# Ranks by pairs of experts, expert 0's rows in halves, and three experts looked up ahead

## The edit

Ranks go by pairs of experts (k = 0 to 3) and not by groups of four. For expert 0, `find_rows` is done in two halves, and `lookup` and `b_ro` count halves for all experts. Three experts are looked up ahead (`LOOK = 3`), each of the others after an even half of the products. The gathered rows of the next expert are turned after the odd half's first product, which is before the second product of the even half. Two operations that spread the threshold are one.

```diff
@@ -53,7 +53,7 @@
...
-LOOK = 5
+LOOK = 3
@@ -784,31 +783,33 @@
...
-            def prefixes(g):
-
+            def prefixes(k):
+
+                g, m = k // 2, k % 2
                 if g:
                     pe.wait_ge(b_ch, 2)
                 for w, ready in enumerate((b_eq, b_gt)):
-                    for e in range(g * HE, (g + 1) * HE):
+                    for e in range(2 * k, 2 * k + 2):
...
-                        if e % 2:
-                            last.then_inc(b_px, 1)
-
-            def ranks_before_columns(g):
-
-                pe.wait_ge(b_to, 4 * g + 4)
-                if g:
+                    last.then_inc(b_px, 1)
+
+            def ranks_before_columns(k):
+
+                pe.wait_ge(b_to, 2 * k + 2)
+                pe.wait_ge(b_fr, k)
+                if k >= 2:
                     pe.wait_ge(b_ta, 2)
...
                 last.then_inc(b_pf, 1)
@@ -832,26 +833,31 @@
                 pe.wait_ge(b_ta, 1 + e // 2)
                 pe.wait_ge(b_be, e + 1)
                 if e >= 1:
-                    pe.wait_ge(b_ro, e)
+                    pe.wait_ge(b_ro, 2 * e)
                 if e >= LOOK:
-                    pe.wait_ge(c_ve, e - LOOK + 2)
-                    pe.wait_ge(c_gT, 2 * (e - LOOK + 2))
+                    pe.wait_ge(c_ve, e - LOOK + 1)
+                    pe.wait_ge(c_gT, 2 * (e - LOOK + 1))
                 for c in range(CH):
                     for b in range(BLK):
                         last = pe.matmul(looked_up(e)[c // 4][:, (c % 4) * 96:(c % 4) * 96 + TW],
                                          begun[:, e % 2, b, c * 128:(c + 1) * 128], table[:, e, b, :],
                                          start=(b == 0), stop=(b == BLK - 1))
-                last.then_inc(b_lo, 1)
+                    if c % 4 == 3:
+                        last.then_inc(b_lo, 1)
 
             prefixes(0)
             ranks_before_columns(0)
+            prefixes(1)
             prefix_changes(0)
             lookup(0)
+            ranks_before_columns(1)
             prefix_changes(1)
-            prefixes(1)
-            ranks_before_columns(1)
+            prefixes(2)
+            ranks_before_columns(2)
             lookup(1)
+            prefixes(3)
             prefix_changes(2)
+            ranks_before_columns(3)
             prefix_changes(3)
             for e in range(2, LOOK):
                 lookup(e)
@@ -862,7 +868,7 @@
                 if e == 0:
                     pe.wait_ge(b_ta, E // 2)
                 else:
-                    pe.wait_ge(b_ro, min(e + LOOK - 1, E))
+                    pe.wait_ge(b_ro, 2 * min(e + LOOK, E))
@@ -909,20 +915,24 @@
             turn_gathered(0)
             val_logits(0)
             for n in range(2 * E):
-                ahead = n // 2 + 1 if n % 2 == 0 and n // 2 + 1 < E else None
+                e = n // 2
                 if n == 2 * E - 1:
                     turn_gathered(E - 1, (1,))
                     val_logits(E - 1)
                     expert_down(n - 1)
                 expert_up(n)
-                if ahead is not None:
-                    turn_gathered(ahead, (0, 1) if ahead < E - 1 else (0,))
-                if 1 <= n < 2 * E - 1:
+                if n % 2 == 0:
+                    if n >= 2:
+                        expert_down(n - 1)
+                    if e + LOOK < E:
+                        lookup(e + LOOK)
+                elif e + 1 < E - 1:
+                    turn_gathered(e + 1)
                     expert_down(n - 1)
-                if ahead is not None and ahead < E - 1:
-                    val_logits(ahead)
-                if n % 2 == 1 and n // 2 + LOOK < E:
-                    lookup(n // 2 + LOOK)
+                    val_logits(e + 1)
+                elif e + 1 == E - 1:
+                    expert_down(n - 1)
+                    turn_gathered(E - 1, (0,))
             expert_down(2 * E - 1)
@@ -1131,12 +1141,13 @@
...
-            def keep_totals(g):
-
...
+            def keep_totals(k):
+
+                g, m = k // 2, k % 2
+                for w in range(2):
+                    act.wait_ge(b_px, 2 * k + w + 1)
...
                              ).then_inc(b_to, 1)
@@ -1145,9 +1156,11 @@
                 act.copy(table[:, 2 * k:2 * k + 2, :, 0:HALF + 1], table_bank(k)).then_inc(b_ta, 1)
 
             keep_totals(0)
+            keep_totals(1)
             keep_table(0)
             keep_table(1)
-            keep_totals(1)
+            keep_totals(2)
+            keep_totals(3)
             keep_table(2)
             keep_table(3)
 
@@ -1174,7 +1187,7 @@
                     act.wait_ge(c_up, k + 1)
                     act.activation(act1[:, n % 2, f, :], B[2 + k % 4][:, :], ACT.Gelu,
                                    bias=b1_s[:, n // 2, f:f + 1]).then_inc(c_ge, 1)
-                if n % 2 == 0 and n // 2 + 1 < E:
+                if n % 2 == 1 and n // 2 + 1 < E:
                     keep_gT(n // 2 + 1, (0, 1) if n // 2 + 1 < E - 1 else (0,))
                 if n == 2 * E - 2:
                     keep_gT(E - 1, (1,))
@@ -1526,41 +1539,41 @@
...
-            dve.scalar_tensor_tensor(out=thr_b[:], in0=thr_i[:, 0:1], scalar=16, in1=thr_i[:, 1:2],
-                                     op0=ALU.logical_shift_left, op1=ALU.bitwise_or).then_inc(b_th, 1)
-            dve.wait_ge(b_th, 2)
-            dve.tensor_copy(spread[:].bitcast(i32), thr_b[:].to_broadcast([128, 128])).then_inc(b_sp, 1)
+            dve.scalar_tensor_tensor(out=spread[:].bitcast(i32), in0=thr_i[:, 0:1].to_broadcast([128, 128]), scalar=16,
+                                     in1=thr_i[:, 1:2].to_broadcast([128, 128]),
+                                     op0=ALU.logical_shift_left, op1=ALU.bitwise_or).then_inc(b_sp, 1)
...
-            def compare(g):
+            def compare(k):
 
                 for to, op, ready in ((eq, ALU.is_equal, b_eq), (gt, ALU.is_gt, b_gt)):
-                    for e in range(g * HE, (g + 1) * HE):
+                    for e in range(2 * k, 2 * k + 2):
...
-            def first_ranks(g):
-
...
+            def first_ranks(k):
+
+
+                dve.wait_ge(b_pf, k + 1)
+                g, m = k // 2, k % 2
+                pair = slice(2 * m, 2 * m + 2)
+                equal, above = [B[4][:, w * 4:(w + 1) * 4].rearrange("p (e b) -> p e b", e=2) for w in range(2)]
@@ -1581,48 +1594,55 @@
             def columns_begun(e):
 
                 if e >= 2:
-                    dve.wait_ge(b_lo, e - 1)
+                    dve.wait_ge(b_lo, 2 * (e - 1))
                 for b in range(BLK):
                     last = dve.tensor_scalar(begun[:, e % 2, b, :], rank_u[:], first[:, b, e:e + 1], None,
                                              ALU.is_ge)
                 last.then_inc(b_be, 1)
 
-            def find_rows(e):
-
-                k = e % 2
-                dve.wait_ge(b_lo, e + 1)
-                for q in range(2):
+            def find_rows(e, halves=(0, 1)):
+
+                k, n = e % 2, 2 * e + halves[-1] + 1
+                dve.wait_ge(b_lo, n)
+                for q in halves:
                     looked = looked_up(e)[q][:, 0:384].rearrange("p (c n) -> p c n", c=4)
-                    last = dve.tensor_tensor(slot[:, k, 4 * q:4 * q + 4], number_s[:, 4 * q:4 * q + 4],
-                                             looked[:, :, HALF], ALU.subtract)
-                last.then_inc(b_sl, 1)
-                dve.wait_ge(b_sl, e + 1)
-                for c in range(CH):
-                    at = (c % 4) * 96
-                    last = dve.tensor_scalar(passed[:, c, :], looked_up(e)[c // 4][:, at:at + HALF],
-                                             slot[:, k, c:c + 1], None, ALU.is_le, ALU.add,
-                                             accum_out=place[:, k, c:c + 1])
-                last.then_inc(b_pl, 1)
-                dve.wait_ge(b_pl, e + 1)
-                for q in range(2):
+                    dve.tensor_tensor(slot[:, k, 4 * q:4 * q + 4], number_s[:, 4 * q:4 * q + 4],
+                                      looked[:, :, HALF], ALU.subtract).then_inc(b_sl, 1)
+                dve.wait_ge(b_sl, n)
+                for q in halves:
+                    for c in range(4 * q, 4 * q + 4):
...
+                dve.wait_ge(b_pl, n)
+                for q in halves:
                     looked = looked_up(e)[q][:, 0:384].rearrange("p (c n) -> p c n", c=4)
-                    last = dve.scalar_tensor_tensor(out=row[:, e, 4 * q:4 * q + 4],
-                                                    in0=looked[:, :, HALF + 1], scalar=float(HALF),
-                                                    in1=place[:, k, 4 * q:4 * q + 4], op0=ALU.mult, op1=ALU.add)
-                last.then_inc(b_ro, 1)
...
+                                             ).then_inc(b_ro, 1)
 
             compare(0)
+            compare(1)
             first_ranks(0)
             choose(0)
             columns_begun(0)
+            find_rows(0, (0,))
+            find_rows(0, (1,))
```

(116 more changed lines are left out.)

## What the kernel has to compute

```python
h = h + _L0_attn_ref(_layernorm(h), ...)
x_flat = _layernorm(h).reshape(N, 128)          # N = 22528
logits = x_flat @ Wr                            # 8 experts
probs = softmax(logits, axis=0)
vals, idx = top_k(probs.T, 1024)                # per expert
selected = x_flat[idx]                          # 8 x 1024 x 128
hid = gelu(einsum('ecd,edf->ecf', selected, W1) + b1)   # F = 512
out_e = einsum('ecf,efd->ecd', hid, W2) + b2
output = zeros.at[idx].add(vals * out_e)        # added into h
```

## The kernel as it stood

| what | before |
|---|---|
| median of 3 runs | 1003.22 us |
| time of the profiled execution | 1003.29 us |
| span of the profiled execution | 1001.5 us |
| busy PE / PEld / DVE / ACT / POOL | 90 / 85 / 65 / 71 / 65% |
| POOL indirect gathers, L1750, x64 | 62.9 us, mean 983 ns, idle before 84.5 us |
| POOL indirect adds, L1760, x64 | 100.7 us, mean 1573 ns, idle before 21.9 us |
| PE products of the second layer, L902, 812 to 1002 us, x512 | 65.1 us |
| PE products of the first layer, L890, 812 to 1002 us, x126 | 59.1 us |

### Profiler output for the unedited kernel

One profiled execution on the slowest core, in us unless ns is written; L12 is line 12 of the kernel. 1 busy time (PEld: TensorE's weight loads), 2 busy tenths in 40 slices (PEclk: granted clock), 3 DMA queues, 4 the chain that ended last, 5 costly groups with the idle time before them and its releaser, 6 DMA issues.

```text
span 1001.5 us, 25376 instructions
## 1 busy us (share of the span) xinstructions
PE 899.0 (90%) x6911; PEld 850.1 (85%) x6911; DVE 646.1 (65%) x2351; ACT 711.9 (71%) x1691; POOL 646.5 (65%) x768
## 2 busy tenths in 40 slices
PE   7999999999999999999999999999645489997742
PEld 7999999999999999999999999999534367765641
DVE  6777777777777777777777777777667824211100
ACT  4888888888888888888888888887536145543211
POOL 3766776776677677667667767765200378888884
PEclk9999999999999999999999999999955579998956
DMA  7344344334434444443443443346420013333332
GB/s 242 97 125 122 109 120 124 110 108 129 115 109 120 125 109 114 125 111 109 121 125 109 119 123 109 108 130 212 92 54 0 25 51 44 42 40 43 37 38 24
DMA packets 108512, 99.36 MB, mean 99 GB/s; under 512 B 35263, under 2 KB 90047, under 8 KB 108223
## 3 DMA queue, kind: packets, MB, share of 16 engines
q1 hardware_dynamic: 96063, 90.36, 32.0%
q0 software_dynamic: 11264, 8.40, 6.3%
q10 hardware_dynamic: 1152, 0.20, 0.1%
HBM read 70.92 MB, written 27.98 MB: 99 GB/s over the span
## 4 chain that ended last, share of the span: by engine, by line
PE 79%; POOL 9%; DVE 6%; issue 3%; DMA 1%; ACT 1%; SPq 0%; DVEq 0%; ACTq 0%; POOLq 0%
PE bank L396 11%; PE bank L397 11%; PE bank L398 11%; PE bank L624 9%; POOL out L1760 7%; PE bank L569 4%; PE bank L667 4%; PE bank L634 4%; PE bank L659 3%; PE bank L890 3%; PE bank L663 3%; PE bank L902 2%; PE bank L580 2%; PE bank L637 2%; PE bank L645 1%
## 5 line engine op out<-in xcount | busy, mean ns | idle before, releaser
L1674 POOL TENSOR_TENSOR parts<-xs,parts 128x858 fp32r<-128x858 f32 x124 | 250.4, 2019 | 13.5 <-ACT parts L935 13.2
L951 ACT ACTIVATE shared<-bank,bup_s 128x352 f32<-128x352 f32 x256 | 134.7, 551 | 33.1 <-PE bank L398 33.1
L1686 POOL TENSOR_TENSOR rs<-rs,half_s 128x3 f32<-128x3 f32 x128 | 118.7, 928 | 10.0
L396 PE MATMUL bank<-parts 128*128 128x286 f32 x384 | 121.2, 316 | 1.4 <-DVE parts L1211 1.3
L935 ACT CAST parts<-xs 128x858 fp32r<-128x858 f32 x128 | 115.7, 904 | 8.3 <-DMA xs<-in_x 4.4
L1679 POOL TENSOR_TENSOR parts<-shared,parts 128x352 fp32r<-128x352 f32 x64 | 60.9, 951 | 88.5 <-ACT parts L956 88.5
L1750 POOL DMA_INDIRECT xs<-xm_dram,row x64 | 62.9, 983 | 84.5 <-DVE row L1609 65.3
L1760 POOL DMA_INDIRECT out<-lg_y,row x64 | 100.7, 1573 | 21.9 <-issue 18.6
L398 PE MATMUL bank<-parts 128*128 128x286 f32 x384 | 113.5, 296 | 0.0
L397 PE MATMUL bank<-parts 128*128 128x286 f32 x384 | 113.1, 295 | 0.0
L976 ACT ACTIVATE xm<-h,shift,rs 128x128 f32<-128x128 f32 x192 | 94.5, 495 | 15.8 <-POOL shift L1693 15.7
(11 more groups left out here) (211 smaller groups left out, 2523.5 us busy)
## 6 DMA issues: line engine op xcount, KB each, us to landing
xs<-in_x SPq DMA_DIRECT2D x128, 429.0 KB, 3.3
w_s<-in_w SPq DMA_DIRECT2D x2, 2048.0 KB
out<-h SPq DMA_DIRECT2D x64, 56.0 KB
xm_dram<-xm SPq DMA_DIRECT2D x64, 56.0 KB
out<-h SPq DMA_DIRECT2D x64, 55.5 KB
xm_dram<-xm SPq DMA_DIRECT2D x64, 55.5 KB
shared<-in_txt SPq DMA_DIRECT2D x64, 32.0 KB, 2.9
out<-h SPq DMA_DIRECT2D x64, 32.0 KB
```

The costliest lines, as they stand in the source:

```text
L396: pe.matmul(to, w_lo, x_hi, start=start, stop=False)
L951: act.activation(hid[:, m, 0:2 * TOK], of[:, 0:2 * TOK], ACT.Relu, bias=bup_s[:, m:m + 1]).then_inc(s_ra, 1)
L1674: pool.tensor_tensor(xs_lo[:, part, :], xs[:, par, part, :], xs_hi[:, part, :].bitcast(f32), ALU.subtract).then_inc(s_xl, 1)
L1686: pool.tensor_tensor(rs[:, 1, :], rs[:, 0, :], half_s[:, 0:3], ALU.pow).then_inc(s_r[1], 1)
```

## Forecast, written ahead of the run

GpSimd's stream of gathers and adds was taken to set the end by its start. From 1003.2 us, 1.9 for expert 1's earlier gathers and 0.15 for a wait were subtracted: 1001.2 us, range 1000.2 to 1002.4.

## On the chip

The kernel needs nearly the same time, 0.41% less.

The changed kernel took 1000.88 us (median of 20 runs, 999.32 to 1005.29), the kernel before 1005.48 us in the same comparison (median of 20, 1002.83 to 1008.01). The ratio is 0.9959, 95% interval 0.995 to 0.9969: 4.1 us faster, interval 3.1 to 5.0. The profiled execution took 999.93 us, with a span of 998.1 us, 3.4 us shorter than before.

The account below looks back on a forecast made before the run.

Parts of the forecast that it names:

- An idle of 0.96 us of VectorE ahead of the first ranks goes: VectorE before expert 0's first ranks at 781.05: ranks by pairs remove the idle, with the merged operation 1.15 us earlier.
- Expert 0's rows in halves: VectorE ahead of the first gather: half of the 1.38 us lookup saves 0.7, half of the 2.36 us row finding about 1.0.
- The whole forecast for the first gather, 2.8 us earlier: Start of GpSimd's stream: first gather at 786.1 and not at 788.97, not kept in full.
- row to gather takes another 1.08: Expert 1's rows, ready at 796.25, to GpSimd: gathers start at 797.3 and not at 799.25, leaving 1.9 us.
- the 0.9 us that the forecast gave back: GpSimd after expert 0's eight gathers: it wants expert 1's rows at 796.4, but those gathers start at 797.3.
- Three experts looked up ahead and not five pay for what was added: Ahead of the first product: two lookups and row searches fewer, at least 1.38 + 2.36 us each, pay for later work.
- The 0.15 us: GpSimd's wait for a product at 837.34, 0.15 us longer than usual: goes, as both results of expert 0 come in time.

Follow-up runs that it names:

- expert 1's rows late: The changed kernel with first_ranks(3) and choose(3) placed before find_rows(1) on VectorE; ratio to the kernel before 0.9980 (0.9969 to 0.9991).

## Looking back

### Why the prediction was right or wrong

It was forecast that the time would fall by 2.0 us to 1001.2 us; it fell by 4.1 us (3.1 to 5.0) to 1000.88 us. The direction and the mechanism hold, the size was half. That 1001.2 and 1000.88 lie so close is luck: the forecast started from 1003.2 us, and the kernel before took 1005.48 us in this comparison, so a start 2.3 us too low and a gain 2.1 us too small cancelled.

**The main cause, shown:** in its last stage GpSimd issues 128 indirect DMAs (gathers of rows and adds into the output) with gaps of 0.30 us and one wait of 2.5 us near the end. This stream takes 203 us before and after, and the end follows its start. The change starts it 2.71 us earlier, counted from VectorE's first comparison of the scores with the threshold (first gather after 8.36 us, before 11.07). With ranks by groups of four experts and expert 0's rows found whole again in the changed kernel, it was 10.98 us again, and the ratio to the kernel before rose from 0.9959 (0.995 to 0.9969) to 0.9989 (0.9978 to 0.9999).

**An idle of 0.96 us of VectorE ahead of the first ranks goes, with 0.2 us for the merged threshold operation (forecast 1.15 us): right in sum.** The idle went. With only the first ranks put back behind the counts of all four experts, the first gather came 1.06 us later and the kernel took 1.5 us more. The merged operation saved 0.12 us in the trace, not 0.2.

**Expert 0's rows in halves bring 0.7 us of lookup and 1.0 us of row finding: right in size.** With expert 0's rows found whole the first gather came 1.57 us later and the kernel took 1.8 us more. The whole forecast for the first gather, 2.8 us earlier, stands against 2.71 + 0.12.

**Expert 1's rows reach GpSimd late, because "row to gather takes another 1.08", so that 1.9 us of the 2.8 are left: this step failed.** The rows of expert 1 were ready at the forecast time: VectorE's timeline of the changed kernel shows them.

```profile
793.31 0.21 DVE L1609 TENSOR_TENSOR slot<-number_s,bank 128x4 f32<-128x4 f32 x2
...
795.51 0.23 DVE L1622 SCALAR_TENSOR_TENSOR row<-bank,place 128x4 int32<-128x4 f32 x2
```

The first of L1622's two operations ends at about 795.67, 18.47 us after the first compare. The forecast had 796.25, which is 18.55 us after a first compare at 777.70 (777.90 less the 0.2 us of the merged operation). What was mis-sized is the time from a written row to the start of its gather. The 1.08 us was read at the very first gather of the kernel before. Expert 1's gather started 0.27 us after its rows, at 795.94, which is also when the gather ahead of it let it start. With expert 1's rows written 1.69 us too late for GpSimd, its gather again started 0.27 us after them. So the 0.9 us that the forecast gave back (from 796.4 to 797.3) were kept. But only just: rows later than 795.67 would have cost time.

**Three experts looked up ahead and not five pay for what was added, and both first results come in time: right.** TensorE's timeline of the changed kernel:

```profile
799.15 1.95 PE L877 MATMUL bank<-ident_s,xs 128*128 128x128 f32 x8
...
822.62 3.73 PE L908 MATMUL bank<-w_s,shared 128*128 128x128 f32 x32
```

Turning the gathered rows starts at 799.15, and the second product of expert 0's second half, from 822.62, is done for a result at 827.8, wanted at 833.9. With five experts looked up ahead again, GpSimd waited 2.47 us in all for the first two results, and the kernel took 2.9 us more (its trace shows a stream 1.38 us longer). The 0.15 us by which the kernel before waited for its second result went, but that saved nothing: GpSimd's single DMAs were longer by 0.27 us in sum (163.69 us busy, before 163.42).

**What stays open.** The failed step explains 0.9 of the 2.1 us by which the gain was forecast too small. The traces show 2.71 us from ranks and rows and 0.12 us from the merged operation, 2.8 in all; the ratio says 4.1 us, at least 3.1. So 1.3 us, at least 0.3, are not in the traces. The kernel with old ranks and rows but the new lookups and products was 1.1 us (0.1 to 2.2) faster than the kernel before, though its trace from the first compare to the last add is 0.59 us longer; the merged operation alone gave 0.4 us (-0.9 to 1.6). Neither shows where such a rest would lie.

Part of it may go with TensorE's granted clock, whose mean over an execution varied between 0.925 and 0.934. Of the 55 executions of the kernel before that were timed beside the experiments, the 24 at 0.932 or more took 1003.6 us on average, and the 31 below it 1005.9 us. The changed kernel had 14 of its 20 at 0.932 or more, with an average of 1000.5 us. Compared at that clock the difference is 3.2 us, near the 2.8 of the traces. Whether the change itself makes the higher clock more frequent, or chance did, is not shown; the clocks of the 20 executions of the kernel before in the main comparison are not on record.

The 0.58 us by which the changed kernel's profiled execution was ahead at the end of the search is no evidence for a further gain: in the seven other kernels profiled, the same up to there but for the merge, the first compare came 0.67 to 1.79 us later than in the changed one.

### What to carry to other kernels

Where one engine issues an unbroken queue of DMAs to the end, look for when its first one can start, and split the work ahead of it so that only what the first DMA needs is done first. Then ask, from each producer's timeline, when the second and third items are wanted; an earlier start is worth only what the producers can follow, as five lookups ahead showed with 2.5 us of waits. Do not carry a latency read from the first use of an idle engine over to its later ones; look for a second place in the trace where it waits. And where a gain of 3 us is looked for in 1000, compare executions at the same granted clock, and count times in the trace from a marker close to the change.

### What the runs showed of the hardware

The first indirect DMA after 62 to 65 us without GpSimd work started 1.0 us after its rows, in the kernel before (787.97 to 788.97, the end of both halves) as in the changed one (784.56 to 785.56). After an idle of 1.99 us it started 0.27 us after them, and the first add with five experts ahead 0.28 us after its result (827.93 to 828.21). Whether the length of the idle or the first use makes the difference was not tried.

Most of GpSimd's long DMAs are those that start during a VectorE operation that reads both inputs from SBUF. VectorE weighs each result with two operations of equal size, an add with one input in PSUM (L1662 in the changed kernel, `bank` to `lg_y`) and a multiply with both in SBUF (L1667), each 128 x 512 and 0.69 us. VectorE's and POOL's timelines of the changed kernel:

```profile
870.52 0.69 DVE L1667 TENSOR_TENSOR lg_y<-lg_y,val 128x512 f32<-128x512 f32 x1
...
895.99 0.69 DVE L1662 TENSOR_TENSOR lg_y<-bank,b_s 128x512 f32<-128x512 f32 x1
```

```profile
869.36 0.95 POOL L1772 DMA_INDIRECT xs<-xm_dram,row  x1 [0.30 <-issue]
870.61 1.42 POOL L1772 DMA_INDIRECT xs<-xm_dram,row  x1 [0.30 <-issue]
872.33 0.94 POOL L1772 DMA_INDIRECT xs<-xm_dram,row  x1 [0.30 <-issue]
...
896.18 0.94 POOL L1772 DMA_INDIRECT xs<-xm_dram,row  x1 [0.31 <-issue]
```

The gather at 870.61, 0.09 us after the start of the multiply, took 1.42 us, its neighbours 0.95 and 0.94. The gather at 896.18, 0.19 us after the start of the add, took its usual 0.94. In the eight traces 37 gathers started 0.08 to 0.50 us after the start of such a multiply, and each ended 0.81 to 0.83 us after the multiply's end, so the earlier one had started, the longer it took (1.00 to 1.43 us, usual 0.94). The 17 output adds that started so ended 1.42 to 1.50 us after it and took up to 2.01 us (usual 1.55). The 30 DMAs that started as long after the start of the add with one input in PSUM took 0.94 to 1.03 and 1.55 to 1.62 us. In the five cases in which a DMA started 0.02 to 0.05 us after the multiply, the DMA kept its time and the multiply took 0.75 to 0.77 us; a multiply that began at 861.92, in the middle of the add issued from 861.17, changed nothing. These are not the only long ones: the gather at 812.17 took 1.14 us and started beside `columns_begun` (L1599, from 812.02).

It looks as if the first part of a DMA's issue and the multiply can't run together, and whichever starts first goes on. The Trainium skill, SBUF — State Buffer, Who interferes with whom, says that VectorE's tensor_tensor has no two-port mode, but with both inputs in SBUF contends with GpSimd's reads. The traces agree, with 0.05 to 0.5 us a time; which read of GpSimd's it is, no run shows, and no run took the multiplies away. How many DMAs start inside a multiply differs from kernel to kernel, 5 to 10, and costs 1.0 us (five experts ahead) to 2.6 us (expert 1's rows late) in sum. Without this sum GpSimd's DMAs take 161.4 to 162.1 us in all eight traces, with it 162.5 to 164.5. This sum is most of what made the streams of these kernels differ where no wait did.

The output adds' own landing showed at one place: GpSimd waited for the landing of an add that it had issued by 973.24 and went on at 975.75. The Trainium skill, Perfetto Trace Analysis, DMA Instruction — SWDGE (GPSIMD), says that the profile's end of such an instruction is the end of writing descriptors and not of moving the data; this wait of 2.50 us agrees.
